# Attention across heads: sums over a head moved partly to TensorE, and the output mixing done with placing matrices

## The edit

For 5 of the 8 queries of a partition, VectorE still multiplies, but the sum over 16 is done on TensorE: 16 accumulating matmuls with the identity as the stationary operand, in two halves of 64 partitions, read the cube with a stride; this is done once for scores and once for values. GpSimd multiplies and VectorE sums the other 3 queries. The exponential is split into two instructions, for the queries that are not summed on TensorE and for those that are. Query and key of the last 8 tokens are projected apart, the query in four groups of 32 partitions, so that 64 columns instead of 256 are produced. The three transposition rounds go: each query's output is written with a mask of 4 groups (128 x 64) and used as the stationary operand against a 0/1 matrix that places it, and all products accumulate in one bank. Those matrices are loaded with the weights (368 more columns of 128 partitions, 188 KB per core). The zero matmuls are placed anew.

```diff
@@ constants
-WARM = {"load": 4, "norm0": 1, "norm1": 4, "norm2": 6, "heads": 8, "rest": 5, "pieces": 1, "rows": 2, "back": 2,
+WARM = {"load": 4, "norm0": 1, "norm1": 4, "norm2": 6, "scores": 1, "heads": 5, "rest": 1, "back": 2,
         "norm4": 8}
...
-KEY_SHARE, VALUE_SHARE = 3, 2
-PART = HALF // PARTS
-MIXED = PART * TOK * HD // D
-PIECES = D // HD
-MIX_ROWS = IMG * 2 * MIXED
-assert PART * TOK * HD == MIXED * D
+SUMMED = 5
+GROUP = 4
+SPAN = 5
+HALVES = 2
+MIX_COLUMNS = 2 * HALVES * 2 * IMG * SPAN + HALVES * IMG * 2 * TOK
...
+def mix_places():
+
+    first = np.zeros((P, 2, HALVES, IMG, 2, SPAN), np.float32)
+    for p in range(P):
+        b, i, s = p // FIRST, p % FIRST // TOK, p % FIRST % TOK
+        for odd in range(2):
+            first[p, odd, (odd + s // GROUP) % HALVES, i, b, (s + GROUP * odd) // (2 * GROUP)] = 1
+    rest = np.zeros((P, HALVES, IMG, 2 * TOK), np.float32)
+    for p in range(P):
+        at = TOK * (p // REST) + FIRST - TOK + p % REST
+        rest[p, at // GROUP % HALVES, IMG - 1, at // (2 * GROUP)] = 1
+    return np.concatenate([first.reshape(P, -1), rest.reshape(P, -1)], axis=1)
...
+        score_sums = a_bank[3][:, 0:SUMMED * HEADS].rearrange("p (a h) -> p a h", h=HEADS)
+        value_sums = a_bank[1][:, 0:SUMMED * HD].rearrange("p (a d) -> p a d", d=HD)
+        mixed = a_bank[0][:, 0:IMG * 2 * TOK]
+        on_pe, not_on_pe = slice(0, SUMMED), slice(SUMMED, QUERIES)
+        on_pool = slice(SUMMED, HALF)
@@ gpsimd
-            a = slice(KEY_SHARE, HALF)
-            cube = [P, HALF - KEY_SHARE, HEADS, HD]
+            cube = [P, HALF - SUMMED, HEADS, HD]
             pool.wait_ge(q_copied, 1)
             pool.wait_ge(first_copied, 1)
-            nc.gpsimd.tensor_tensor(heads_prod[:, a], q_sb[:, a].unsqueeze(2).to_broadcast(cube),
+            nc.gpsimd.tensor_tensor(heads_prod[:, on_pool], q_sb[:, on_pool].unsqueeze(2).to_broadcast(cube),
                                     k_sb.unsqueeze(1).to_broadcast(cube), ALU.mult).then_inc(pool_products, 1)
             pool.wait_ge(first_copied, 2)
 
             pool.wait_ge(heads_exp, 1)
-            for a in (slice(VALUE_SHARE, PART), slice(PART, HALF)):
-                cube = [P, a.stop - a.start, HD, HEADS]
-                nc.gpsimd.tensor_tensor(heads_prod[:, a], hs[:, a].unsqueeze(2).to_broadcast(cube),
-                                        v_sb.unsqueeze(1).to_broadcast(cube), ALU.mult).then_inc(pool_products, 1)
+            nc.gpsimd.tensor_tensor(heads_prod[:, on_pool], hs[:, on_pool].unsqueeze(2).to_broadcast(cube),
+                                    v_sb.unsqueeze(1).to_broadcast(cube), ALU.mult).then_inc(pool_products, 1)
@@ tensor
-            qk_rest, v_rest = s_bank[:, 1], f_bank[0][:, 0:D]
-            add_bias(qk_rest, "l1_qkv_b", slice(0, 2 * D))
+            k_rest, q_rest_bank, v_rest = s_bank[:, 1, 0:D], f_bank[0][:, 0:D // 4], f_bank[0][:, 0:D]
+            quarters = [(slice(P // 4 * n, P // 4 * (n + 1)), slice(D // 4 * n, D // 4 * (n + 1))) for n in range(4)]
+            add_bias(k_rest, "l1_qkv_b", slice(D, 2 * D))
+            for r, f in quarters:
+                nc.tensor.matmul(q_rest_bank[r], first_row[:, r], row[:, rowat["l1_qkv_b"]][:, f], start=True, stop=False)
...
             pe.wait_ge(rest_ready, C)
-            project(qk_rest, x_rest, "l1_qkv", 3 * D, slice(0, 2 * D), start=False).then_inc(heads_full, 1)
+            for k in range(C):
+                for r, f in quarters:
+                    nc.tensor.matmul(q_rest_bank[r], x_rest[:, k, r], weight("l1_qkv", k, 3 * D, f),
+                                     start=False, stop=k == C - 1)
+            project(k_rest, x_rest, "l1_qkv", 3 * D, slice(D, 2 * D), start=False).then_inc(heads_full, 1)
             project(v_first, x_first, "l1_qkv", 3 * D, slice(2 * D, 3 * D), start=False).then_inc(heads_full, 1)
+            stay_warm(a_bank[3], "scores")
+
+            def sum_products(o):
+
+                for n in range(HD):
+                    for r in (slice(0, P // 2), slice(P // 2, P)):
+                        last = nc.tensor.matmul(o[r], ident(r, P // 2), heads_prod[r, on_pe, :, n],
+                                                start=n == 0, stop=n == HD - 1)
+                last.then_inc(pe_sums, 1)
+
+            pe.wait_ge(dve_products, 1)
+            sum_products(score_sums)
+
+            pe.wait_ge(rest_step, 1)
             add_bias(v_rest, "l1_qkv_b", slice(2 * D, 3 * D))
             project(v_rest, x_rest, "l1_qkv", 3 * D, slice(2 * D, 3 * D), start=False).then_inc(heads_full, 1)
             pe.wait_ge(residual_ready, 4)
             add_bias(total, "l1_out_b")
             add_residual(total, h[:])
-            stay_warm(a_bank[3], "heads")
-
-
-            pieces = heads_t.rearrange("p (h r j) -> p h r j", h=PARTS, j=PIECES)
-
...
+            pe.wait_ge(q_copied, 1)
+            stay_warm(a_bank[0], "heads")
...
+            pe.wait_ge(dve_products, 2)
+            sum_products(value_sums)
+
+            wait_weight("mix_at")
+            at = weight("mix_at", 0, 0, slice(0, MIX_COLUMNS - HALVES * IMG * 2 * TOK)).rearrange(
+                "p (o f i b m) -> p o f i b m", o=2, f=HALVES, i=IMG, b=2)
+            at_rest = weight("mix_at", 0, 0, slice(MIX_COLUMNS - HALVES * IMG * 2 * TOK, MIX_COLUMNS)).rearrange(
+                "p (f c) -> p f c", f=HALVES)
+            columns = mixed.rearrange("p (i b m) -> p i b m", i=IMG, b=2)
+
+            def mix(n):
+
+                first = TOK * n // (2 * GROUP)
+                for f in range(HALVES):
+                    last = nc.tensor.matmul(columns[P // 2 * f:P // 2 * (f + 1), :, :, first:first + SPAN],
+                                            omask[:, n].rearrange("p g d -> p (g d)"), at[:, n % 2, f],
+                                            start=False, stop=n == 0)
+                return last
 
             pe.wait_ge(rest_out, 1)
-            nc.tensor.transpose(f_bank[0][0:HD, 0:P], heads_o[:, HALF], ident(slice(0, P), P)).then_inc(heads_t_full, 1)
-            stay_warm(a_bank[4], "rest")
-            transpose_heads(0)
-            mix_rows(0)
-            transpose_heads(1)
-            transpose_rows(0)
-            stay_warm(a_bank[4], "pieces")
-            mix_rows(1)
-            stay_warm(a_bank[4], "rows")
-            transpose_rows(1)
-            stay_warm(a_bank[4], "back")
+            for f in range(HALVES):
+                nc.tensor.matmul(mixed[P // 2 * f:P // 2 * (f + 1)], omask_rest.rearrange("p g d -> p (g d)"), at_rest[:, f],
+                                 start=True, stop=False)
+            stay_warm(f_bank[1], "rest")
+            pe.wait_ge(heads_out, 1)
+            for n in range(HALF - 1, SUMMED - 1, -1):
+                mix(n)
+            pe.wait_ge(heads_out, 2)
+            for n in range(SUMMED - 1, -1, -1):
+                last = mix(n)
+            last.then_inc(mix_full, 1)
+            stay_warm(f_bank[1], "back")
             wait_weight("l1_out")
-            pe.wait_ge(mix_ready, PARTS)
+            pe.wait_ge(mix_ready, 1)
@@ scalar
-            act_e.wait_ge(heads_in, 1)
-            a.activation(hs, hs, ACT.Exp, scale=HD ** -0.5).then_inc(heads_exp, 1)
...
+            for n, own in enumerate((not_on_pe, on_pe)):
+                act_e.wait_ge(heads_in, n + 1)
+                a.activation(hs[:, own], hs[:, own], ACT.Exp, scale=HD ** -0.5).then_inc(heads_exp, 1)
+            act_e.wait_ge(mix_full, 1)
+            a.activation(xt[:], mixed.rearrange("p (m c) -> p c m", c=C), ACT.Copy).then_inc(mix_ready, 1)
@@ vector
+            def shifted(own, scores):
+                n = own.stop - own.start
+                step(v.tensor_reduce(hlim[:, own], scores, AX.X, ALU.max))
+                v.tensor_tensor(hs[:, own], scores, hlim[:, own].unsqueeze(2).to_broadcast([P, n, HEADS]), ALU.subtract
+                                ).then_inc(heads_in, 1)
+
+            def masked(own, values):
+                cube = [P, own.stop - own.start, GROUP, HD]
+                v.tensor_tensor(omask[:, own], values.unsqueeze(2).to_broadcast(cube),
+                                share[:, own].unsqueeze(3).to_broadcast(cube), ALU.mult).then_inc(heads_out, 1)
+
+            cube, square, quarter = [P, SUMMED, HEADS, HD], [P, HEADS, HD], [P, HEADS // 4, HD]
 
             dve.wait_ge(heads_full, 2)
             v.tensor_copy(q_sb.rearrange("p a d -> p (a d)"), a_bank[0][:, 0:P]).then_inc(q_copied, 1)
             dve.wait_ge(q_copied, 1)
 
             dve.wait_ge(first_copied, 1)
-            step(v.tensor_tensor(heads_prod[:, 0:KEY_SHARE], q_sb[:, 0:KEY_SHARE].unsqueeze(2).to_broadcast(cube),
-                                 heads_of(f_bank[1][:, 0:D]).unsqueeze(1).to_broadcast(cube), ALU.mult))
-            v.tensor_reduce(hs[:, 0:KEY_SHARE], heads_prod[:, 0:KEY_SHARE], AX.X, ALU.add)
+            v.tensor_tensor(heads_prod[:, on_pe], q_sb[:, on_pe].unsqueeze(2).to_broadcast(cube),
```

(125 more changed lines are left out.)

## The program it belongs to

```python
def proj(W, b):
    y = jnp.einsum('nse,fe->nsf', x, W) + b
    return y.reshape(n, s, h, d).transpose(0, 2, 1, 3)
Q, K, V = proj(Wq, bq), proj(Wk, bk), proj(Wv, bv)
scores = jnp.einsum('nqhd,nkhd->nhqk', Q, K) * scale
attn = jax.nn.softmax(scores, axis=-1)
out = jnp.einsum('nhql,nlhd->nqhd', attn, V)
out = out.reshape(n, s, e)
return jnp.einsum('nse,fe->nsf', out, Wo) + bo
```

## The kernel as it stood

| | before |
|---|---|
| time, median of 3 (lowest, highest) | 152.71 us (152.43, 153.18) |
| span of the profiled execution, slowest core | 150.8 us |
| spans of the 8 cores | 146.4 to 150.8 us |
| PE busy | 133.8 us (89%), 778 instructions |
| DVE busy | 72.4 us (48%), 201 instructions |
| ACT busy | 48.3 us (32%), 126 instructions |
| POOL busy | 32.8 us (22%), 48 instructions |
| DMA | 25.47 MB, mean 169 GB/s |
| chain that ended last | PE 59%, DVE 16%, issue 8%, DMA 6%, POOL 4% |

### Profiler output for the unedited kernel

The page is one execution under the profiler, slowest core; times in us unless marked ns, Lnnn a source line. Parts: engine busy times, 40 slices in busy tenths (PEclk is TensorE's granted clock), DMA queues, the critical chain, the costliest instruction groups (busy, mean ns, idle before and its releaser), DMA issues.

```text
span 150.8 us, 2130 instructions; the slowest of 8 cores (146.4 to 150.8 us)
## 1 busy us (share of the span) xinstructions
PE 133.8 (89%) x778; PEld 80.2 (53%) x778; DVE 72.4 (48%) x201; ACT 48.3 (32%) x126; POOL 32.8 (22%) x48
## 2 busy tenths in 40 slices
PE   5598897999899999896599897989999999999990
PEld 4254563536634665575378664434564565464350
DVE  0001653500574104498712667864467939945603
ACT  3001441352473341211220226245431832641320
POOL 8210200100100001246300490060014303501701
PEclk9999999999999999999956999999999999999998
DMA  4899999999999999999976000010001001000000
GB/s 114 157 289 337 323 348 328 341 342 341 337 289 294 347 335 356 341 299 349 339 168 147 26 0 0 14 49 0 0 0 52 11 2 49 10 0 4 0 0 20
DMA packets 7243, 25.47 MB, mean 169 GB/s; under 512 B 1317, under 2 KB 2425, under 8 KB 5881
## 3 DMA queue, kind: packets, MB, share of 16 engines
q1 hardware_dynamic: 6800, 25.11, 52.6%
q10 hardware_dynamic: 434, 0.24, 0.8%
HBM read 24.61 MB, written 0.07 MB: 164 GB/s over the span
## 4 chain that ended last, share of the span: by engine, by line
PE 59%; DVE 16%; issue 8%; DMA 6%; POOL 4%; SPq 3%; ACT 2%; POOLq 0%; DVEq 0%; ACTq 0%
PE f_bank L509 7%; PE a_bank L509 6%; PE a_bank L674 5%; PE f_bank L860 5%; DMA w<-in_weights 4%; PE f_bank L877 3%; PE a_bank L548 2%; SPq L426 2%; POOL rstd L438 2%; PE f_bank L526 2%; PE a_bank L630 2%; DMA w<-w 2%; PE a_bank L526 2%; PE s_bank L522 2%; PE s_bank L844 2%
## 5 line engine op out<-in xcount | busy, mean ns | idle before, releaser
L438 POOL TENSOR_TENSOR rstd<-var_eps,minus_half 72x1 f32<-72x1 f32 x14 | 8.1, 583 | 99.5 <-DVE var_eps L1220 93.9
L877 PE MATMUL f_bank<-w,hid 128*72 128x256 f32 x64 | 15.5, 382 | 0.0
L1218 DVE BATCH_NORM_STATS2 stats<-a_bank 72x6 f32<-72x256 f32 x4 | 1.7, 428 | 24.2 <-PE a_bank L674 8.4
L509 PE MATMUL a_bank<-w,xt 128*72 128x256 f32 (+1 forms) x40 | 12.8, 445 | 0.5 <-ACT xt L1026 0.5
L860 PE MATMUL f_bank<-w,x 128*72 128x512 f32 x24 | 11.0, 597 | 0.2 <-ACT x L1135 0.2
L509 PE MATMUL f_bank<-w,xt 128*72 128x512 f32 (+1 forms) x28 | 10.2, 505 | 0.9 <-DVE xt L1237 0.6
L877 PEld LDWEIGHTS f_bank<-w,hid 128*72 128x72 f32 x64 | 8.6, 143 | 3.8
L674 PE MATMUL a_bank<-w,scratch 128*72 128x256 f32 x36 | 8.3, 380 | 0.1
L509 PEld LDWEIGHTS a_bank<-w,xt 128*72 128x72 f32 x40 | 5.8, 153 | 4.4 <-issue 2.8
L548 PE MATMUL a_bank<-w,scratch 128*72 128x256 f32 x12 | 5.6, 640 | 2.6 <-DMA w<-in_weights 2.6
L993 ACT ACTIVATE z<-centred,rstd 72x128 f32<-72x128 f32 x5 | 2.0, 401 | 18.3 <-POOL rstd L438 18.3
(11 more groups left out here) (264 smaller groups left out, 260.3 us busy)
## 6 DMA issues: line engine op xcount, KB each, us to landing
w<-in_weights SPq DMA_DIRECT2D x10, 1024.0 KB, 25.2
w<-in_weights SPq DMA_DIRECT2D x6, 768.0 KB, 20.6
w<-in_weights SPq DMA_DIRECT2D x8, 512.0 KB, 16.8
w<-in_weights SPq DMA_DIRECT2D x12, 256.0 KB, 17.0
w<-in_residuals SPq DMA_DIRECT2D x1, 1440.0 KB
w<-w SPq DMA_DIRECT2D x18, 36.0 KB
kc<-in_constants SPq DMA_DIRECT2D x1, 279.0 KB, 7.6
scratch<-in_patches ACTq DMA_DIRECT2D x3, 72.0 KB, 6.1
```

Of the source, the lines that this page charges most:

```text
L438: nc.gpsimd.tensor_tensor(rstd[:, n:n + 1], var_eps[:, n:n + 1], minus_half[:], ALU.pow).then_inc(rstd_ready, 1)
L509: last = nc.tensor.matmul(o, lhs[:, k], weight(name, k, n, cols), start=start and k == 0, stop=stop and k == kn - 1)
L877: product = nc.tensor.matmul(o, hid[:, k], weight(f"e{e}_down", k, D, slice(0, D)), start=k == 0 and not last, stop=k == FB - 1)
```

## On the chip

New time over old: 1.0148, so slower.

The changed kernel took 154.65 us (median of 4, 153.67 to 155.23), the kernel before beside it 152.94 us (152.43 to 153.28): a ratio of 1.0148, 95% interval 1.0096 to 1.0199. It is slower, by 1 to 2%.

A forecast was written before the change was run, and what follows sets the result against it. The stage to projection `l1_out` was taken as one engine at a time: VectorE, then TensorE and ScalarE in turns. The projection would start near 76.0 us instead of 80.31, about 4.3 earlier; 3.7 off 152.71 gave 149.0 us, 147.0 to 151.6.

The forecast's parts named there:

- So I take 40 ns, 2.6 us.: Each sum on TensorE: 64 matmul records of 64x64 tiles with 80 columns, at 40 ns a record, 2.6 us.
- The strided 64-partition matmuls don't overlap and cost some 90 ns or more a record: Sums on TensorE, strongest way to slower: 5.8 us a sum, two add over 6 us, ending near 154.5; slower 0.12.
- Since the removed rounds lie on the chain, most of this reaches the end.: Transposition rounds before projection `l1_out`: it starts about 4.3 us earlier, and 3.7 us comes off the 152.71 total.
- the 1,280 products: VectorE's multiplication in the score half: 1,280 instead of 768 elements per partition, estimated 1.6 us from 0.95 for 768.
- the clock's fall in the old rounds: Projection `l1_out`: it took 1.61 us where four like matmuls took 1.08 later; no gain from that was counted.

## Afterwards

### Why the prediction was wrong

The forecast was 149.0 us, 147.0 to 151.6; 154.65 was measured, where the kernel before took 152.94. Two terms of its sum were wrong, a load that it counted at nothing and the price of a sum on TensorE. With only the first put right the kernel took 152.26 us, with only the second 154.67, with both 148.04.

**The main cause of the slowdown is the added load of placing matrices, which the sum did not count at all.** The residual rows, biases and gains that GpSimd adds to and works into the experts' inputs, stand behind the weights on one queue. GpSimd's first operation on them waits for their transfer; it began at 85.4 us before and at 88.4 after (mean of 8 cores). GpSimd's 5 us of work then met VectorE's selection of experts and held its small operations (2.08 us in place of 0.16 on the slowest core; on all eight one of them ends 0.02 to 0.03 us behind GpSimd's long operation). On two of eight cores TensorE's clock fell behind that wait, to 0.50 on the slowest one. On that core the two cost 2.7 us (18.0 us from the normalisation behind the attention to the first expert's, 15.3 undisturbed) and 2.4 us (16.2 for the next stretch, 13.8 undisturbed). With nothing but the 368 columns loaded, the old kernel took 1.0113 [1.0052, 1.0173] of its time. With only the residual rows moved to another queue, the changed kernel took 0.9924 [0.9881, 0.9966], and the way from that normalisation to the first expert's was 15.3 us on every core in place of 15.4 to 18.0.

Why the load delays the rows by 3.0 us is explained in part. The 188 KB alone, at 334 GB/s, would be an estimated 0.56 us. The stream also ran at 325 GB/s in 15 to 65 us against 330 before, and at 321 against 334 in the first ten of them (mean of cores). With the load padded to rows of a multiple of 512 bytes the kernel took 153.15 us (1.0010 [0.9965, 1.0055]), but in its profile the rows came at 88.5 us all the same. The rest is open.

The Trainium skill ("Advanced Engine Details and Errata", VectorE Performance Modes) says that GpSimd shares VectorE's second port to SBUF, so that GpSimd's instructions and VectorE's two-port modes block each other. The trace agrees as far as it goes: 72x4 operations that end within 0.04 us of GpSimd's, and a reduction of one operand between them that is not held. In which mode an operation ran no profile shows.

**"So I take 40 ns, 2.6 us."** This was the price of a sum on TensorE, from other small-tile matmuls (45 and 28 ns a record), and it was mis-sized: a sum took 4.58 us, 71.6 ns a record, so two cost 4.0 us more than forecast. The stage, from the attention's first bias matmul to the next normalisation, was to get 4.3 us shorter and got 0.8 shorter in the median of the cores; 0.7 us of that is TensorE's clock in the projection on the slowest cores. The sums read every sixteenth element. Over 128 partitions a record took 143 ns for 80 columns. With the products written so that a sum reads neighbouring elements, the 64 records took 2.43 us, close to the forecast's 2.6; the stage then was 18.83 us, 5.1 us below the median of before (23.91).

The Trainium skill ("SBUF — State Buffer", the box in "Door 1: The DMA port swizzle") says that SBUF gives full bandwidth for accesses within one 16-byte line and less when each goes to a new line. That fits the runs: 64 bytes between elements, half the rate.

**"The strided 64-partition matmuls don't overlap and cost some 90 ns or more a record."** This was the way named to slower. The danger was named with the wrong mechanism, and that its time, 154.5 us, lies beside the measured 154.65 is luck. The halves did overlap: 71.6 ns a record as two halves of 64 partitions, 143 as one record over 128. It was the stride, and by itself it would have left the kernel slightly faster, as the run with only the rows' queue changed shows, where the sums were as slow (0.9924).

**"Since the removed rounds lie on the chain, most of this reaches the end."** This failed by the same late rows. With the products packed the stage lost 4.3 us against the changed kernel and the time stayed at 154.67 us: the chain had gone over to the transfer of the residual rows, which landed at 92.49 us on the slowest core while VectorE had been ready since 90.0. With the residual rows on the other queue as well it was 148.04 us (0.9680). So a gain of the forecast's order, 4.9 us, came with both amended and with neither alone.

What held: the 1,280 products (1.49 us against 1.6), and that the clock's fall in the old rounds was a reserve, left out of the sum: the projection took 0.91 us in place of 1.61.

### What to carry to other kernels

A load that nobody waits for can still cost: look at what stands behind it on its queue, when that lands, and which engine then runs into which. Before counting a shorter stage as won, look for a transfer that lands at its own time just behind it; it can cap the gain, as it did here (stage 4.3 us shorter, time unchanged). Take the price of a matmul from rows with the same stride of the moving operand, and let the producing engine write the order that TensorE reads: VectorE's products cost 1.49 us in either order here.

### What the runs showed of the hardware

- TensorE took 143 ns for 80 fp32 columns 64 bytes apart over 128 partitions, about twice an estimated 67 ns from its plain records (215 ns for 256 columns). Packed, a pair of 64-partition records took 76 ns, strided 143.
- A 72x4 VectorE operation that takes 0.16 us otherwise took 2.08 and ended 0.02 us behind GpSimd's 72x1024 operation; a reduction of 72x4 that ran within the latter took its 0.15 us.
- Two 64x64 tiles on the diagonal, writing different partitions of one PSUM bank, ran side by side: 38 ns a record packed, where one behind the other would be an estimated 67. The Trainium skill ("TensorEngine Tiling (Array Packing)", Gotcha 1: PSUM Pressure) says that different row tiles cannot access the same bank simultaneously; the measurement differs, for tiles that share no partitions of the output.
- 188 KB more per core in one stream of 25 MB went with rows that came 3.0 us later, where the bytes alone, at 334 GB/s, would be an estimated 0.56.
